# Row copies of the load stage on ScalarE, its squares on GpSimd, and the wave's "up" difference formed by TensorE in fp32

**Trace summary.** How to read it: one execution, slowest core, us unless ns; L and a number is a source line. 1 busy time by engine, 2 the same in 40 slices (tenths; PEclk the granted TensorE clock), 3 DMA queues, 4 the chain that set the end, 5 groups by cost and what they waited for, 6 DMA issues and landing times.

```text
span 325.3 us, 4340 instructions
## 1 busy us (share of the span) xinstructions
PE 223.4 (69%) x1315; PEld 141.3 (43%) x1315; DVE 213.9 (66%) x1039; ACT 143.2 (44%) x322; POOL 30.2 (9%) x35
## 2 busy tenths in 40 slices
PE   5099667455556443000008998999999899999996
PEld 5076333432223111000007993623333677777786
DVE  5459999899999996888888776921221452332122
ACT  4077552656655444000021755966455047434430
POOL 6076462000000000000000000000000000000000
PEclk9679997955555555555558999999999769999999
DMA  8999700600000004200000000000000000000000
GB/s 110 149 242 240 164 0 2 226 33 0 4 0 0 1 0 165 93 0 1 0 1 0 2 2 1 2 0 0 2 1 0 2 0 0 2 1 0 2 0 28
DMA packets 17916, 12.01 MB, mean 37 GB/s; under 512 B 1629, under 2 KB 15718, under 8 KB 17894
## 3 DMA queue, kind: packets, MB, share of 16 engines
q1 hardware_dynamic: 17382, 11.50, 15.6%
q10 hardware_dynamic: 512, 0.25, 0.5%
HBM read 11.52 MB, written 0.23 MB: 36 GB/s over the span
## 4 chain that ended last, share of the span: by engine, by line
PE 46%; DVE 40%; issue 5%; DMA 4%; ACT 3%; ACTq 1%; DVEq 0%
PE ps L929 9%; PE ps L916 8%; DVE region_w L1137 7%; DVE xsq_s L1159 6%; DVE xsq_s L1153 5%; PE ps L825 5%; PE ps L836 5%; DMA ctx_n<-in_ctx_dram 4%; PE ps L761 4%; DVE m_s L1130 3%; DVE xsq_s L1152 3%; DVE region_x L1114 3%; DVE region_d L1067 3%; DVE region_w L1127 3%; PE ps L649 2%
## 5 line engine op out<-in xcount | busy, mean ns | idle before, releaser
L750 PE MATMUL ps<-keys_x,ones 128*100 128x344 f32 x4 | 2.6, 802 | 44.5 <-ACT keys_x L549 44.5
L929 PEld LDWEIGHTS ps<-region_w,region_x 128*128 128x128 f32 x256 | 29.6, 192 | 2.2 <-issue 2.0
L618 ACT ACTIVATE region_x<-ps,b_t 128x448 f32<-128x448 f32 x32 | 20.0, 633 | 23.6 <-PE ps L916 21.2
L1137 DVE TENSOR_TENSOR_SCAN region_w<-m_s,region_w 128x100 f32<-128x100 f32 x70 | 29.7, 424 | 1.0 <-ACT region_w L519 0.6
L929 PE MATMUL ps<-region_w,region_x 128*128 128x128 f32 x256 | 29.7, 275 | 0.0
L713 PE MATMUL ps<-region_x,scaled_i 128*128 128x500 bf16 (+2 forms) x15 | 8.3, 553 | 30.3 <-ACT region_x L525 27.8
L595 ACT ACTIVATE region_d<-ps,d_inv 128x512 f32<-128x512 f32 x32 | 20.1, 684 | 16.5 <-PE ps L825 16.5
L916 PE MATMUL ps<-xt_s,region_x 128*128 128x448 f32 x64 | 25.7, 545 | 0.5 <-ACT xt_s L465 0.5
L439 POOL TENSOR_TENSOR region_x<-ctx_n 100x1024 f32<-100x1024 f32 x12 | 22.8, 1901 | 23.2 <-DVE aa_n L1050 13.8
L1159 DVE CUSTOM_DVE_ANT_0 xsq_s<-xsq_s,region_x 128x101 f32<-128x101 f32 x70 | 18.6, 266 | 6.1 <-ACT region_x L536 1.9
L1153 DVE SCALAR_TENSOR_TENSOR xsq_s<-key,keys 128x100 f32<-128x100 f32 x70 | 21.9, 313 | 0.0
(11 more groups left out here) (183 smaller groups left out, 477.8 us busy)
## 6 DMA issues: line engine op xcount, KB each, us to landing
ctx_n<-in_ctx_dram SPq DMA_DIRECT2D x24, 240.0 KB, 6.4
region_x<-in_L_ffn_W_dram SPq DMA_DIRECT2D x1, 2048.0 KB, 9.0
w_s<-in_L_ffn_w_dram SPq DMA_DIRECT2D x2, 256.0 KB, 5.3
se_n<-n_L_ffn_slot_embeds_dram SPq DMA_DIRECT2D x1, 256.0 KB, 8.5
ctx_n<-in_ctx_dram ACTq DMA_DIRECT2D x8, 30.0 KB
x_s<-in_x_dram SPq DMA_DIRECT2D x2, 112.0 KB
out_dram<-x_s SPq DMA_DIRECT2D x4, 56.0 KB
wc_n<-in_L_xattn_W_dram SPq DMA_DIRECT2D x1, 128.0 KB
```

Of the source, the lines that this page charges most:

```text
L929: last = T.matmul(dst, ht_s[:, e % 2, q, t * P:(t + 1) * P], ew2_s[:, e, q, :], start=(q == 0), stop=(q == Q - 1))
L1137: v.tensor_tensor_scan(cost[:, s + 1, 1:R], m_s[:, s % 3, :], cost[:, s + 1, 1:R], cost[:, s + 1, 0:1], ALU.min, ALU.add).then_inc(wave_r, 1)
```

**Timings so far.**

- median of 3 runs: 326.54 us (326.25 to 327.37)
- profiled execution, own time: 327.1 us
- profiled execution, span of the trace: 325.3 us
- busy: PE / PE weight loads: 223.4 us (69%) / 141.3 us (43%)
- busy: DVE / ACT / POOL: 213.9 us (66%) / 143.2 us (44%) / 30.2 us (9%)
- load stage (to the last store of distances): 0 to 59.2 us
- wave (70 steps): 59.0 to 124.0 us
- traceback (70 steps): 124.1 to about 177 us

**Task.**

```python
def _align_one(small, large):            # small: 1500 x 128 context, large: 56 x 128 tokens
    aa = jnp.sum(small * small, -1)[:, None]; bb = jnp.sum(large * large, -1)[None, :]
    D = jnp.sqrt(jnp.maximum(aa + bb - 2.0 * small @ large.T, 0.0))
    # R[i,j] = D[i,j] + min(R[i-1,j], R[i,j-1], R[i-1,j-1])
    R = _dtw_cost(D)
    # from the last cell back to (0,0): argmin of (diagonal, up, left) at every step
    i_idx, j_idx, valid = _backtrack(R, T_small, T_large)
    contrib = small[i_idx] * valid[:, None]
    return jnp.zeros((T_large, d)).at[j_idx].add(contrib)
...
x = x + jnp.tanh(g_xattn[0]) * vmap(_align_one)(ctx, layernorm(x))
x = x + jnp.tanh(g_ffn[0]) * soft_moe(layernorm(x), ...)     # 8 experts x 64 slots, rms-normed slot embeddings
x = x + jnp.tanh(g_xattn[1]) * linear_of_two(layernorm(x), ctx, W, b)
x = x + jnp.tanh(g_ffn[1]) * top2_experts(layernorm(x), ...)  # 8 experts, 512 hidden
```

**Change tried.** In the load stage the copy with the tokens' squares added (`rows_out`) moves from VectorE to ScalarE, all five chunks of squares are made by GpSimd and summed by VectorE, and the squares and scalings of the slot embeddings move from VectorE to ScalarE. The last four partitions of the context rows, which ScalarE's queue brought for the whole context in eight DMAs, are brought by SyncE's queue unit by unit; the wait on `ctx_rest` goes. In the wave the "up" subtraction of each step (`above`) is gone: the minima are kept in a ring of three times five steps, and TensorE forms cost minus minimum for five steps with two fp32 products (negated identity and identity), ahead of the bf16 product of the sides. The "side" subtraction now stands behind the scan instead of between minimum and scan.

```diff
@@ -90,7 +89,7 @@
         ctx_n = sb("ctx_n", [P, B * C, D])
 
         region_x = sb("region_x", [P, B * L])
-        squares = region_x[:, 3536:3536 + 4 * POOL_SQ * D].rearrange("p (r h c d) -> p r h c d", r=2, h=2, d=D)
+        squares = region_x[:, 3536:3536 + 4 * TC * D].rearrange("p (r h c d) -> p r h c d", r=2, h=2, d=D)
         ctx_t = region_x[:, 7072:7072 + RINGC * TN].rearrange("p (r n) -> p r n", n=TN)
         rows_s = region_x[:, 9072:9072 + 2 * TN].rearrange("p (r n) -> p r n", n=TN)
 
...
@@ -130,6 +129,8 @@
         hit = xsq_s[:, 0:2 * R].rearrange("p (r n) -> p r n", n=R)
         below = xsq_s[:, 2 * R:4 * R].rearrange("p (r n) -> p r n", n=R)
 
+        m_ring = [ap.rearrange("p (s n) -> p s n", n=N) for ap in
+                  (region_x[:, 6536:6536 + DG * N], region_x[:, 11168:11168 + DG * N], xsq_s[:, 0:DG * N])]
         bb_n = sb("bb_n", [P, PAIRS])
         stats = sb("stats", [P, TT, 6])
         mv = sb("mv", [P, TT, 2])
...
@@ -321,6 +320,10 @@
         def ring(s):
 
             return s % (RING * DG)
+
+        def least(s0, s1):
+
+            return m_ring[s0 // DG % 3][:, s0 % DG:s0 % DG + s1 - s0, :]
 
         def spread(at, steps):
 
...
@@ -357,10 +360,11 @@
 
             for u in range(UN):
                 t, q = unit(u)
-                for b in (2 * q, 2 * q + 1):
-                    sp.dma_start(ctx_v[0:MAIN, b, TC * t:TC * t + TC, :],
-                                 ctx_in[b, TN * t:TN * t + TN, :].rearrange("(c p) d -> p c d", p=N)[0:MAIN, :, :])\
-                      .then_inc(ctx_part[u], 16)
+                for p0, p1 in ((0, MAIN), (MAIN, N)):
+                    for b in (2 * q, 2 * q + 1):
+                        sp.dma_start(ctx_v[p0:p1, b, TC * t:TC * t + TC, :],
+                                     ctx_in[b, TN * t:TN * t + TN, :].rearrange("(c p) d -> p c d", p=N)[p0:p1, :, :])\
+                          .then_inc(ctx_part[u], 16)
                 if u == 2:
                     sp.dma_start(se_n[:, :, :], slot_embeds.rearrange("e t d -> (e t) d").rearrange("(k p) d -> p k d", p=P))\
                        .then_inc(se_in, 16)
...
@@ -386,7 +390,7 @@
             sp.dma_start(ew1_s, eW1.rearrange("e d f -> d e f")).then_inc(ew1_in, 16)
 
             sp.wait_ge(gap_up, STEPS)
-            sp.wait_ge(u_up, STEPS)
+            sp.wait_ge(exit_ps, NSP)
             sp.dma_start(ew2_s, eW2.rearrange("e (q p) d -> p e q d", p=P)).then_inc(ew2_in, 16)
 
             for t in range(0, TT, 2):
...
@@ -428,14 +432,12 @@
 
             for u in range(UN):
                 t, q = unit(u)
-                if u == 0:
-                    pool.wait_ge(ctx_rest, 16 * B)
-                pool.wait_ge(ctx_part[u], 32)
+                pool.wait_ge(ctx_part[u], 64)
                 if u >= 1:
                     pool.wait_ge(sq_up, u)
                 if u >= 2:
                     pool.wait_ge(aa_pool, u - 1)
-                rows = ctx_v[0:N, 2 * q:2 * q + 2, TC * t:TC * t + POOL_SQ, :]
+                rows = ctx_v[0:N, 2 * q:2 * q + 2, TC * t:TC * t + TC, :]
                 g.tensor_tensor(squares[0:N, u % 2, :, :, :], rows, rows, ALU.mult).then_inc(sq_up, 1)
 
             pool.wait_ge(dist_ps, ND)
...
@@ -465,17 +467,12 @@
                 a.activation(xt_s[:, t * P:(t + 1) * P], bank(XT_BANKS[n][t])[:, 0:P], ACT.Copy,
                              scale=scale).then_inc(xt_up, 1)
 
-            for b in range(B):
-                act.dma_start(ctx_v[MAIN:N, b, :, :],
-                              ctx_in[b, :, :].rearrange("(c p) d -> p c d", p=N)[MAIN:N, :, :]).then_inc(ctx_rest, 16)
-
             act.wait_ge(consts, 4)
             for i, scale in enumerate((1.0, TIE, EXIT, -1.0)):
                 a.activation(scaled_i[:, i, :], ident[:, :], ACT.Copy, scale=scale).then_inc(scaled_i_up, 1)
+            a.activation(neg_i[:, :], ident[:, :], ACT.Copy, scale=-1.0).then_inc(scaled_i_up, 1)
             roots(1, 0)
             roots(1, 1)
-            nsq = [0]
-
             def context_out(u, h):
 
                 t, q = unit(u)
...
@@ -486,27 +483,38 @@
                 a.activation(ctx_t[:, i % RINGC, :], bank(CT_BANKS[i % 3])[:, 0:TN], ACT.Copy,
                              accum_out=csum_g[:, 2 * q + h, t:t + 1]).then_inc(ctx_up, 1)
 
-            def norms(u):
+            def rows_out(u):
 
                 t, q = unit(u)
-                for h in range(2):
-                    c = TC * t + POOL_SQ
-                    if nsq[0] >= 2:
-                        act.wait_ge(aa_act, nsq[0] - 1)
-                    a.activation(junk_a[0:N, nsq[0] % 2, :], ctx_v[0:N, 2 * q + h, c, :], ACT.Square,
-                                 accum_out=aa_n[0:N, lane(2 * q + h, c):lane(2 * q + h, c) + 1]).then_inc(aa_act, 1)
-                    nsq[0] += 1
-
-            for u in range(UN):
-                context_out(u, 0)
-                context_out(u, 1)
+                act.wait_ge(prod_ps, u + 1)
+                if u == 0:
+                    act.wait_ge(bb_up, TT)
+                if u >= 2:
+                    act.wait_ge(turned_ps, 2 * (u - 1))
+                a.activation(rows_s[:, u % 2, :], bank(PROD_BANKS[u % 2])[:, 0:TN], ACT.Identity,
+                             bias=bb_n[:, q:q + 1]).then_inc(rows_up, 1)
+
+            for u in range(UN + 1):
+                if u < UN:
+                    context_out(u, 0)
+                    context_out(u, 1)
                 if u == 0:
                     act.wait_ge(xt_ps, TT)
                     a.activation(xt_s[:, :], bank(7), ACT.Copy, scale=-2.0).then_inc(xt_up, 2)
-                norms(u)
-                if u == 7:
-                    act.wait_ge(se_sum, 1)
-                    a.activation(se_r[:, :], se_r[:, :], ACT.Sqrt).then_inc(se_root, 1)
+                if u >= 1:
+                    rows_out(u - 1)
+                if u == 5:
+
+                    act.wait_ge(se_in, 16)
+                    for k in range(KS):
+                        a.activation(se_t[:, k * D:(k + 1) * D], se_n[:, k, :], ACT.Square,
+                                     accum_out=se_sq[:, k:k + 1]).then_inc(se_sum, 1)
+                    act.wait_ge(se_sum, KS)
+                    a.activation(se_r[:, :], se_sq[:, :], ACT.Sqrt, scale=1.0 / D).then_inc(se_root, 1)
+                if u == 9:
+                    act.wait_ge(se_inv, 1)
+                    for k in range(KS):
+                        a.activation(se_n[:, k, :], se_n[:, k, :], ACT.Copy, scale=se_r[:, k:k + 1]).then_inc(se_up, 1)
 
             for n in range(WEIGH_LAG + NSP):
                 if n < ND:
...
@@ -706,12 +712,13 @@
 
                 s0, s1 = SPANS[m]
                 at = slice(ring(s0), ring(s0) + s1 - s0)
-                pe.wait_ge(sign_up, m + 1)
-                pe.wait_ge(u_up, s1)
+                pe.wait_ge(wave_r, s1)
                 if m >= 2:
                     pe.wait_ge(exit_up, m - 1)
-                T.matmul(spread(Z_BANKS[m % 2], s1 - s0), scaled_i[:, 1, :], side_r[:, at, :], start=True, stop=False)
-                T.matmul(spread(Z_BANKS[m % 2], s1 - s0), scaled_i[:, 0, :], up_r[:, at, :],
+                T.matmul(spread(Z_BANKS[m % 2], s1 - s0), neg_i[:, :], least(s0, s1), start=True, stop=False)
+                T.matmul(spread(Z_BANKS[m % 2], s1 - s0), ident[:, :], cost[:, s0 + 1:s1 + 1, 0:N], start=False, stop=False)
+                pe.wait_ge(sign_up, m + 1)
+                T.matmul(spread(Z_BANKS[m % 2], s1 - s0), scaled_i[:, 1, :], side_r[:, at, :],
                          start=False, stop=True).then_inc(exit_ps, 1)
 
             def weighed(m):
...
@@ -1030,24 +1037,15 @@
             for t in range(TT):
                 dve.wait_ge(xn_up, t + 1)
                 if t >= 2:
-                    dve.wait_ge(dve_c, done[0] - 1)
-                mark(v.tensor_tensor_reduce(junk_v[:, t % 2, :], xn_s[:, t, :], xn_s[:, t, :], 1.0, 0.0,
-                                            ALU.mult, ALU.add, bb_n[:, t:t + 1]))
-
-            def rows_out(u):
-
-                t, q = unit(u)
-                dve.wait_ge(prod_ps, u + 1)
-                if u >= 2:
-                    dve.wait_ge(turned_ps, 2 * (u - 1))
-                v.tensor_scalar(rows_s[:, u % 2, :], bank(PROD_BANKS[u % 2])[:, 0:TN], bb_n[:, q:q + 1], None,
-                                ALU.add).then_inc(rows_up, 1)
+                    dve.wait_ge(bb_up, t - 1)
+                v.tensor_tensor_reduce(junk_v[:, t % 2, :], xn_s[:, t, :], xn_s[:, t, :], 1.0, 0.0,
+                                       ALU.mult, ALU.add, bb_n[:, t:t + 1]).then_inc(bb_up, 1)
 
             def add_squares(u):
 
                 t, q = unit(u)
                 dve.wait_ge(sq_up, u + 1)
-                v.tensor_reduce(aa_v[0:N, 2 * q:2 * q + 2, 1 + TC * t:1 + TC * t + POOL_SQ], squares[0:N, u % 2, :, :, :],
+                v.tensor_reduce(aa_v[0:N, 2 * q:2 * q + 2, 1 + TC * t:1 + TC * t + TC], squares[0:N, u % 2, :, :, :],
```

(62 more changed lines are left out.)

**Effect.** Change in run time: -5.4%.

| | before | after |
|---|---|---|
| median | 326.95 us (326.25 to 327.37, 4 runs) | 309.52 us (308.0 to 310.22, 4 runs) |
| profiled execution: span | 325.3 us | 308.0 us |

The ratio is 0.9463, with a 95% interval of 0.9421 to 0.9504: 17.4 us less by the medians, against 11 us forecast.

A forecast was written before the change was run, and what follows sets the result against it. The prediction took VectorE to bound the load stage, then TensorE and arriving rows, and VectorE's chain to bound the wave. 326.5 - 8.5 (load stage) - 4 (wave) + 1.5 (path to traceback) = 315.5 us, range 308 to 325.

The forecast's parts named there:

- VectorE limits the load stage, and 5 us of its relief count: Load stage: VectorE never rests between 26 and 37 us, 2.7 us a unit; of the work taken off it some 5 us count.
- my own prices: Load stage, VectorE: row copy 0.73 us a unit off, fifth-chunk sum about 0.3 back; slots' squares 2.6 us, scalings about as long.
- TensorE will bound the units, so only 5 us count: Load stage: TensorE, about 2.65 us a unit, and the arriving rows then bound the units, leaving some 5 us of gain.
- Rows that arrive sooner, net 3.5 us: Load-stage start: about 4 us sooner without the whole-context copy's wait, less some for SyncE's added issues, about 0.4 us each.
- The wave: 4 us forecast: Wave, VectorE's chain: a step goes from 0.905 to 0.85 us without the "up" subtraction; 70 steps give minus 4 us.
- TensorE keeps up with two fp32 products of 500 columns: Wave: TensorE's work for five steps is 3.0 us at full clock, 6.0 at half, against 4.25 of VectorE; full clock expected.
- The strongest case against: Wave: clock stays half, TensorE bounds at 6.0 us per five steps, some 20 us more, about 336 us; slower overall 0.09.
- The path from the last step to the traceback grows by 1.5 us: Between the wave's last step and the traceback: the path was to lengthen by about 1.5 us.

**Why the kernel got faster by 17 us, and where the prediction was right and where it wasn't.**

The main cause is the load stage. Its last store of distances ends at 47.2 instead of 59.2 us in the traces, 11.9 of the 17.3 us between the two spans. Some 8 us of this come from the work that left VectorE, most of them from the squares and scalings of the slot embeddings, and some 4 us from rows that arrive sooner. The wave is the smaller cause, 3.0 us. With the changed load stage and the old wave the kernel takes 312.45 us, a ratio of 0.9606 to the kernel before; with the old load stage and the changed wave 322.94 us, a ratio of 0.9905.

**VectorE limits the load stage, and 5 us of its relief count: right in the mechanism, too small.** With rows arriving late as before, but VectorE relieved, the stage ended at 50.9 us, against 59.0 us without the relief: 8.1 us. By my own prices some 10 us of work left VectorE, 5 us of it on the slots. The step that was mis-sized is "TensorE will bound the units, so only 5 us count". TensorE does bound them, but at 2.50 us a unit (0.86 + 0.99 + 0.65 in the chain), not at 2.65, and VectorE had stood at 2.7. That is about 2.4 us in twelve units. The chain of waits of the kernel before has the same 2.50 us, in a unit in which VectorE doesn't hold TensorE up:

```profile
23.84 0.86 PE ps L649 x10
24.70 0.99 PE ps L663 x4
25.69 0.66 PE ps L674 x5
```

The larger part is the slot embeddings' squares and scalings. With them alone put back on VectorE the kernel took 315.41 us instead of 309.52 us, and the stage ended 6.6 us later. They come in two blocks behind which the units stand still, and I had priced them at their busy time, 2.6 and 2.4 us. In the chain of waits of that kernel the blocks stand for 3.0 and 3.2 us, because in each of them VectorE stood still while GpSimd made a square, and a square of five chunks takes 2.3 to 2.4 us where one of four took 1.9 to 2.0. Behind each block TensorE had been idle for 1.95 us, and its granted clock fell: two products took 1.87 us where they take 0.99 us at the full one, and from 36 to 48 us the granted clock was 0.79, where the kernel after has 1.00. How much of the 6.6 us is the clock's, no run isolates. Nor does such a stall always end in a lower clock: in the kernel before TensorE was idle for 2.75 us behind the slots' squares, and the granted clock from 37 to 48 us was 1.00; it fell only behind the scalings, where TensorE was idle for 2.87 us (0.84 from 48 to 59 us). The row copies and the fifth chunk of squares weren't run by themselves either.

**Rows that arrive sooner, net 3.5 us: the size right, the working wrong.** I had taken 4 us for the earlier start and half a microsecond off for the added DMA issues of SyncE. The first transpose moved from 15.7 to 7.4 us, twice what I took, and the last store moved only 4.1 us when only the rows came sooner (by the time of the whole kernel rather 7 us, a ratio of 0.9785), and 3.7 us on top of the relief. So a gain taken at half its size and a loss taken far too small met near the right sum, which is luck. What ate much of the early start was the tokens: products need them, and VectorE's four operations that normalise them took 5.1 us instead of 1.2 us, because GpSimd's squares now run at the same time. With GpSimd's first square held back until they were done, each pair took 0.60 us again, the first product started at 11.2 instead of 15.0 us, and the stage ended 2.5 us sooner, of some 4.6 us that had been lost. The other 2 us stay open: in that kernel two of the tokens' sums of squares met GpSimd's squares instead and took 2.4 us each, and TensorE waited twice for rows, 0.27 and 0.69 us. The whole time of that kernel, 307.88 us, isn't clearly below the changed kernel's.

**The wave: 4 us forecast, 3.0 us in the traces.** From scan to scan it was 0.905 us before and is 0.86 us now, and was to be 0.85 us by the forecast. Dropping the "up" subtraction freed 0.17 us, and 0.12 us of it came back as predicted: with nothing between minimum and scan the scan waits for the minimum, 0.29 us from start to start where I had put 0.28, and the gap behind the scan grew by 0.01 us. What the forecast left out is every fifth step, in which a wait for the next distances stands in front of the scan: minimum and scan are 0.36 us apart there, and the step takes 0.93 us, nearly what it took before (0.92 to 0.93 us), so that the mean over the wave went from 0.917 to 0.874 us. So a step lost one of its five VectorE instructions, and only a quarter of that instruction's slot was a gain.

**TensorE keeps up with two fp32 products of 500 columns: right.** The strongest case against was a clock that stays at half. The granted clock in the wave is 1.00 with the fp32 products (from 60 to 100 us) and 0.50 without (from 80 to 100 us, with the changed load stage), and it is 1.00 too when the load stage is the old one. At half clock TensorE's work for five steps would have been 6.0 us, by the prediction's estimate, against 4.4 us of VectorE. At the full clock the two fp32 products take the 1.8 us at which I had priced them, and TensorE is busy 26.2 of 40 us:

```profile
60.00:100.00 40.00, 26.22 (x98) 12.48 (x98) 37.75 (x231) 23.75 (x43) 0.90 (x1) 1.00 0.00 1
```

(windows of the kernel after; busy PE, PEld, DVE, ACT, POOL, then the granted clock). The full clock also shortened the old work: the five turned distances of five steps took 1.04 us together at half clock in the old wave and take 0.59 us in the new one.

**The path from the last step to the traceback grows by 1.5 us: wrong.** It went from 2.9 to 2.8 us. The two fp32 products don't need the signs, so they run while ScalarE makes them, and at the full clock the two take 0.94 us for 200 columns, from 109.00 to 109.94:

```profile
109.00 0.60 PE L718 MATMUL ps<-region_x,neg_i 128*128 128x200 f32 x2
...
109.13 0.46 ACT L533 ACTIVATE region_x<-region_x,tiny 128x200 bf16<-128x200 bf16 x1 [0.23 <-DVE region_x L1095]
...
109.44 0.50 PE L719 MATMUL ps<-region_w,ident 128*128 128x200 f32 x2
...
109.78 0.25 PE L721 MATMUL ps<-region_x,scaled_i 128*128 128x200 bf16 x1
```

**1.9 us behind the traceback were not forecast, and nothing shows them to be the change's.** The code there is the same. From the last reduction of the traceback to the end it is 146.8 us in the profile before and 144.9 us after, and between 143.5 and 145.0 us in six other kernels made of parts of the two, the one with only the early rows (145.0) and the one with only the wave changed (143.5) among them. The difference arises ahead of the last experts, where in this profile of before TensorE was granted a lower clock for longer. Over all eight traces the length goes with the time at half clock in this part: 143.5 to 144.1 us in the five that have none, 144.9 and 145.0 us in the two with 3.4 us of it, 146.8 us in the one with 10.2 us. Windows of the kernel before and then of the kernel after, between the soft experts and the last ones:

```profile
255.00:260.00 5.00, 4.83 (x19) 3.93 (x20) 1.97 (x9) 0.62 (x3) 0.00 (x0) 0.57 0.01 3
260.00:267.00 7.00, 6.36 (x29) 5.72 (x30) 4.20 (x18) 2.09 (x9) 0.00 (x0) 0.57 0.00 0
```

```profile
240.00:245.00 5.00, 5.00 (x26) 4.36 (x26) 2.29 (x10) 0.62 (x3) 0.00 (x0) 0.70 0.00 0
245.00:250.00 5.00, 3.88 (x23) 2.71 (x22) 3.57 (x17) 2.61 (x9) 0.00 (x0) 1.00 0.00 0
```

So the sum was right in its sign and its order, 11 us against 17, with the load stage 3.4 us too small (11.9 against 8.5), the wave 1 us too large, and 1.5 us charged to a path that did not grow.

**What to carry to other kernels.**

Price an operation that sits on the limiting engine by what stops behind it, and by what runs beside it, not by its busy time elsewhere: the slots' operations, 5.0 us of VectorE in the kernel before, cost 6.6 us when they were put back, since GpSimd's longer squares stretched them and TensorE, idle behind them, came back at a lower clock. When work moves to GpSimd or starts sooner there, look at which of VectorE's SBUF operations now fall beside it. And removing one of several overlapped instructions from a dependent chain pays only until the next dependency shows: here 0.04 us of the 0.17 us that the instruction had occupied.

**What the runs showed of the hardware that I had not expected.**

Two kinds of VectorE operation on fp32 data in SBUF, a `tensor_scalar` and a sum of squares (`tensor_tensor_reduce`), stood still for nearly the whole length of a GpSimd multiplication that read SBUF. The tokens' normalising, a `tensor_scalar` of 128 x 128, took 333 ns at best and 2347 ns at worst in the kernel after:

```profile
L1010 DVE TENSOR_SCALAR xn_s<-x_s,mv,fac x4: 333/1295/2347, 7.6 to 10.5; 128x128 f32<-128x128 f32 x4
```

(the source view of the first 20 us: duration in ns, min/median/max). With GpSimd's first square held back until they were done, all four took 339 to 347 ns. The sum of squares with both inputs in SBUF went from 0.28 to 1.98 us in the kernel before, beside a square of 1.99 us, and to 2.40 us beside one of 2.42 us in the kernel with the slots back on VectorE. The reductions over the squares and the stores that read PSUM run beside GpSimd in nearly every unit of the kernel after and were not held up: a reduction took 1.45 us beside a square and 1.46 us when GpSimd was idle, a pair of stores 1.15 us beside a square and 1.09 us without. The Trainium skill, "SBUF — State Buffer", section "Who interferes with whom", tells of a port pair that VectorE and GpSimd share, taken by one of them for a whole instruction, by `tensor_scalar` in a two-port mode and by operations with two SBUF inputs, and not by `tensor_reduce`; these rows agree with all three.
